# Other weights for a simulated instruction order, and an output mixing done as one product

### What does this kernel compute?

```python
# layer 0, for each token
xp = x @ w_in + b_in
h = gelu(bn(depthwise3x3(x)))
offset, mask = h @ w_off + b_off, softmax(h @ w_msk + b_msk)   # 4 groups x 9 taps
y = dcn_core(xp, offset, mask) @ w_out + b_out                 # bilinear gather, then the mixing
x = x + gamma1 * layer_norm(y)
x = x + gamma2 * layer_norm(gelu(x @ w_fc1 + b_fc1) @ w_fc2 + b_fc2)
# layer 1, tokens of one image, j < i
t = tanh(f[:, :, None, :] + g[:, None, :, :] + b1)             # 16 features per pair (i, j)
scores = einsum('bija,a->bij', t, w2[:, 0]) + b2[0]
e = exp(scores) * tril
x = x + (e / sum(e)) @ ln(x)
# then: 64 experts, each takes its top 8 tokens of each image, MLP 128-512-128, scatter-add
```

### Which lines change?

The constants of the scheduler get other values. `simulate` gives each engine a time of its own between the end of a step and the moment at which another engine may use it, and `lasts` multiplies the lengths by a factor for each engine. `turn` writes the 64 x 64 quarters of y into chain_ps in such places that all 128 channels lie on the partitions, so that `mix` is one 128 x 128 product with w_out instead of four with halves of it; two of the four quarters are transposes, and two are products with the identity. The signal front_over may be given in a `sample` step of the last image as well.

```diff
@@ -200,15 +200,21 @@
 
 DUE_BLOCKS = 24.6
 EARLY_BANKS = 4
-CHAIN_URGENT = 2
-SAMPLE_URGENT = 1
-READY = 1.3
-SHARE = (1.75, 8, 33)
-CHAIN_BEGIN = 0.8
-HANDOFF = 0.1
+CHAIN_URGENT = 1.552
+SAMPLE_URGENT = 0.73
+READY = 1.715
+SHARE = (1.639, 8.23, 34.917)
+CHAIN_BEGIN = 0.671
+HANDOFF = 0.383
+TENSOR_HANDOFF = 0.308
+TENSOR_STRETCH = 1.25
+SCALAR_STRETCH = 1.044
+VECTOR_STRETCH = 1
 DMA_US = 2.3
 TABLE_US = 1.3
 GATHER_US = 1.25
+HANDOFFS = {"sp": DMA_US, "pool": DMA_US, "pe": TENSOR_HANDOFF}
+STRETCH = {"act": SCALAR_STRETCH, "dve": VECTOR_STRETCH}
 CHAIN = ("turn", "mix", "turn_mid", "hidden", "mlp_out", "turn_norm", "keys")
 CHAIN_AT = (.0, .1, .27, .37, .5, .75, .85)
 LATE_SIDE = ("u_turn", "u_pool", "u_last", "e_hid", "e_turn", "e_out", "c_mix")
@@ -241,6 +247,12 @@
 
 
 def lasts(engine, step):
+    if engine == "pe":
+        return TENSOR_STRETCH * tensor_lasts(step)
+    return STRETCH.get(engine, 1) * other_lasts(engine, step)
+
+
+def other_lasts(engine, step):
     what = step[0]
     if (engine, what) in LASTS:
         return LASTS[engine, what]
@@ -252,13 +264,20 @@
     w = chunk_width(tiles)
     if what == "unit":
         return w * .00079 + .19
-    if what == "score":
-        return w * .0018 + .1
     if what == "exp":
         return w * .00079 + .25
+    return .14 * len(tiles[4 * step[3]:4 * step[3] + 4]) + .2
+
+
+def tensor_lasts(step):
+    what = step[0]
+    if ("pe", what) in LASTS:
+        return LASTS["pe", what]
+    tiles = chunks_of(step[1])[step[2]]
+    if what == "score":
+        return chunk_width(tiles) * .0018 + .1
     q = step[3]
-    turned, summed = len(tiles[4 * q:4 * q + 4]), len(tiles[4 * q - 4:4 * q]) if q else 0
-    return .15 * turned + .32 * summed + .1 if engine == "pe" else .14 * turned + .2
+    return .15 * len(tiles[4 * q:4 * q + 4]) + .32 * (len(tiles[4 * q - 4:4 * q]) if q else 0) + .1
 
 
 def due_times():
@@ -430,7 +449,7 @@
     def begin(n, engine, step, at, end):
         nonlocal serial
         events.append((end, serial, "free", engine, n, step))
-        events.append((end + (DMA_US if engine in ("sp", "pool") else HANDOFF), serial + 1, "done", engine, n, step))
+        events.append((end + HANDOFFS.get(engine, HANDOFF), serial + 1, "done", engine, n, step))
         serial += 2
 
     known = set(todo)
@@ -739,7 +758,7 @@
         w_in = views.take(C)
         w_par = views.take(2 * PARAMS).rearrange("p (h c) -> p h c", h=2)
         b_par = views.take(PARAMS)
-        w_out = sb("w_out", [P, 2, C])
+        w_out = sb("w_out", [P, C])
         w_fc1 = sb("w_fc1", [C, HID])
         w_fc2 = sb("w_fc2", [P, HID // P, C])
         rows = sb("rows", [P, 2 * C])
@@ -1386,6 +1405,8 @@
                     if isinstance(n, int) and n == images - 1 and i == NBAND - 1:
                         v.sem_inc(front_over, 1)
                 elif what == "sample":
+                    if isinstance(n, int) and n == images - 1 and i == 0 and (n, ("weights", NBAND - 1)) not in lasts_["dve"]:
+                        v.sem_inc(front_over, 1)
                     slot = gather_slot(i)
                     g, tt = divmod(i, BAND_SUBS)
                     each = 16 * SAMPLES
@@ -1820,16 +1841,18 @@
 
                     wait(sampled, n, min(2 * i + 1, NSUB - 1))
                     wait(keys_copied, n, i - 1)
-                    turn(chain_ps[:, :P], y[:, b].rearrange("p a b -> p (a b)"), P).then_inc(y_turned.sem, 1)
+                    nc.tensor.sem_inc(pe_step, 1)
+                    for half in range(2):
+                        rows_ = slice(half * SUB, (half + 1) * SUB)
+                        for s in range(2):
+                            last = mm(chain_ps[rows_, s * SUB:(s + 1) * SUB], y[rows_, b, s], ident[rows_, rows_],
+                                      is_transpose=half == 0, start=True, stop=True)
+                    last.then_inc(y_turned.sem, 1)
                 elif what == "mix":
                     r = blk_rows(i)
                     wait(y_copied, n, i)
                     nc.tensor.sem_inc(pe_step, 1)
-                    for s in range(r // SUB):
-                        part = slice(s * SUB, (s + 1) * SUB)
-                        for half in range(2):
-                            last = mm(chain_ps[part, :C], chainT[part, half * SUB:(half + 1) * SUB], w_out[part, half],
-                                      start=half == 0, stop=half == 1)
+                    last = mm(chain_ps[:r, :C], chainT[:, :r], w_out[:], start=True, stop=True)
                     last.then_inc(mixed.sem, 1)
                 elif what == "turn_mid":
                     r = blk_rows(i)
@@ -2092,7 +2115,6 @@
     off = f("L0_conv_w_off").reshape(C, 2, 2 * SAMPLES)
     msk = f("L0_conv_w_msk").reshape(C, 2, SAMPLES)
     b_par = np.concatenate([f("L0_conv_b_off").reshape(2, -1), f("L0_conv_b_msk").reshape(2, -1)], 1)
-    w_out = f("L0_conv_w_out").reshape(2, SUB, C).transpose(1, 0, 2)
     chan = ["b_in", "dw_b", "bn_g", "bn_b", "bn_m", "bn_v"]
     affine = ["ln1_g", "ln1_b", "gamma1", "ln2_g", "ln2_b", "gamma2"]
     w1 = f("L1_attn_W1")
@@ -2108,7 +2130,7 @@
         "w_in": f("L0_conv_w_in"),
         "w_par": np.concatenate([off, msk], 2),
         "b_par": np.repeat(b_par, SUB, 0),
-        "w_out": np.concatenate([w_out, w_out], 0),
+        "w_out": f("L0_conv_w_out"),
         "w_fc1": f("L0_conv_w_fc1"),
         "w_fc2": f("L0_conv_w_fc2").reshape(HID // P, P, C).transpose(1, 0, 2),
         "rows": np.tile(np.concatenate([f("L0_conv_b_out"), f("L0_conv_b_fc2")])[None], (P, 1)),
```

### What did one profiled run look like?

One profiled execution on the slowest core, in us unless ns is written; L12 is line 12 of the kernel. 1 busy time (PEld: TensorE's weight loads), 2 busy tenths in 40 slices (PEclk: granted clock), 3 DMA queues, 4 the chain that ended last, 5 costly groups with the idle time before them and its releaser, 6 DMA issues.

```text
span 14968.2 us, 152204 instructions
## 1 busy us (share of the span) xinstructions
PE 7356.0 (49%) x45113; PEld 3731.0 (25%) x45113; DVE 6039.1 (40%) x17780; ACT 6782.8 (45%) x8224; POOL 6701.4 (45%) x7060
## 2 busy tenths in 40 slices
PE   3345553455534555445544455444554455534567
PEld 2222222222222222222222222222222222222234
DVE  4444334343443334443344333443334433444343
ACT  1245642465434554345533455235552356524464
POOL 4454444444444444444444444444444444444430
PEclk6577776677766777667766677667776677766677
DMA  2111111111111111111111111111111111222325
GB/s 63 50 47 36 34 41 49 43 33 36 42 48 41 35 36 44 46 41 32 37 44 47 40 32 41 44 48 37 33 39 44 48 36 32 60 61 64 98 59 162
DMA packets 453939, 712.03 MB, mean 48 GB/s; under 512 B 146577, under 2 KB 261137, under 8 KB 451473
## 3 DMA queue, kind: packets, MB, share of 16 engines
q0 software_dynamic: 225792, 462.87, 10.8%
q1 hardware_dynamic: 227312, 239.24, 5.0%
HBM read 595.58 MB, written 105.96 MB: 47 GB/s over the span
## 4 chain that ended last, share of the span: by engine, by line
another core or an unknown queue 34%; issue 16%; DVE 15%; PE 14%; ACT 13%; DVEq 6%; DMA 1%; SPq 0%; ACTq 0%
ACT tanh L1705 11%; PE score_ps L1873 6%; DVEq L1234 5%; DVE pool_mem L1399 3%; DVE newton L1268 2%; PE value_ps L1902 2%; DVE rstd L1270 2%; PE side_ps L1805 1%; PE turn_ps L1774 1%; DVE bst L1275 1%; PE chain_ps L1842 1%; DVE y L1402 1%; DVE expoT L1468 1%; DVE mv L1277 1%
## 5 line engine op out<-in xcount | busy, mean ns | idle before, releaser
L1705 ACT ACTIVATE tanh<-key_rep,query 128x896 f32<-128x896 f32 (+7 forms) x6400 | 5547.5, 951 | 3918.3 <-remote 1265.2
L1215 POOL DMA_INDIRECT pool_mem<-patches_odd,pool_mem x3528 | 3350.6, 950 | 3953.4 <-DVE y L1402 2928.0
L1215 POOL DMA_INDIRECT pool_mem<-patches_even,pool_mem x3528 | 3350.6, 950 | 3879.1 <-DVE y L1402 2775.9
L1873 PE MATMUL score_ps<-tanh,score_w 128*32 128x512 f32 (+3 forms) x24320 | 3565.6, 636 | 1814.8 <-ACT tanh L1705 918.0
L1873 PEld LDWEIGHTS score_ps<-tanh,score_w 128*32 128x32 f32 x24320 | 864.6, 125 | 3939.3 <-issue 2756.1
L1902 PE MATMUL value_ps<-values,expoT 128*128 128x129 f32 (+1 forms) x5200 | 1020.2, 344 | 516.8 <-issue 364.6
L1399 DVE TENSOR_TENSOR pool_mem<-pool_mem 128x384 f32<-128x384 f32 x2352 | 1135.5, 551 | 48.2 <-issue 46.9
L1715 ACT ACTIVATE expo<-score_ps,tiny 128x896 f32<-128x896 f32 (+9 forms) x416 | 384.2, 924 | 1509.1 <-remote 829.3
L1902 PEld LDWEIGHTS value_ps<-values,expoT 128*128 128x128 f32 (+1 forms) x5200 | 886.0, 245 | 632.4 <-issue 462.6
L1402 DVE TENSOR_REDUCE y<-pool_mem 128x64 f32<-128x2304 f32 x392 | 1000.8, 2553 | 64.9 <-issue 36.7
L1774 PE MATMUL turn_ps<-ident,expo 128*128 128x128 f32 (+1 forms) x2632 | 585.0, 348 | 729.3 <-DVE expoT L1468 391.3
(11 more groups left out here) (166 smaller groups left out, 6197.6 us busy)
## 6 DMA issues: line engine op xcount, KB each, us to landing
pool_mem<-in_weight SPq DMA_DIRECT2D x64, 1024.0 KB, 9.2
pool_mem<-patches_even,pool_mem POOLq DMA_INDIRECT x3528
pool_mem<-patches_odd,pool_mem POOLq DMA_INDIRECT x3528
patches_even<-pool_mem SPq DMA_DIRECT2D x104, 256.0 KB, 2.0
patches_odd<-pool_mem SPq DMA_DIRECT2D x104, 256.0 KB
pool_mem<-in_x SPq DMA_DIRECT2D x56, 224.0 KB
x_tok<-in_x SPq DMA_DIRECT2D x192, 64.0 KB
x_d<-x SPq DMA_DIRECT2D x192, 64.0 KB
```

The source lines that it names most:

```text
L1215: pool.indirect_dma_start(gathered[:, b, j * 4 * CG:(j + 1) * 4 * CG], None, patches_flat[int(odd)], bass.IndirectOffsetOnAxis(ap=index[:, ...
L1705: nc.scalar.activation(tanh[:, TANH_AT[ui][0]:TANH_AT[ui][1]], key_rep[:, lo:lo + w], ACT.Tanh, bias=query[:, col:col + 1]).then_inc(tanh_ ...
L1873: last = mm(score_ps[32 * col:32 * col + 32, ci % 2, lo:hi], score_w[:, place], tanh[:, TANH_AT[ui][0] + lo:TANH_AT[ui][0] + hi], start=pl ...
```

### How fast was the old version?

| | |
|---|---|
| time, median of 3 runs | 14947.96 us (14919.37 to 14956.61) |
| profiled execution | 14970.19 us, span 14968.2 us |
| granted TensorE clock, mean | 0.698 of full speed |
| TensorE matmul busy | 7356.0 us, 49%, 45113 instructions |
| TensorE weight load busy | 3731.0 us, 25% |
| VectorE busy | 6039.1 us, 40% |
| ScalarE busy | 6782.8 us, 45% |
| GpSimd busy | 6701.4 us, 45% |

### What was expected?

No engine sets the time; the chain that ended last gives 34% to waits without a releaser, 16% to issue. 14,948 - 200 us of hidden waits, mixing 0 to 30 either way, gives about 14,750 us, 8 in 10 between 14,380 and 15,060.

### Did it help?

Run time stayed within half a per cent, up by 0.3%.

| | before | after |
|---|---|---|
| time, median of 41 runs each | 14942.7 us (14893.92 to 14991.62) | 14990.89 us (14938.66 to 15034.24) |
| ratio | | 1.003, 95% interval 1.0023 to 1.0037 |
| span of the profiled execution | 14968.2 us | 15003.3 us |
| granted TensorE clock, mean | 0.698 | 0.700 |

The kernel is 0.3% slower. The first fence is from the page of the kernel after, its busy times and the chain that ended last; they answer to the earlier trace rows.

The account below looks back on a forecast made before the run.

Parts of the forecast that it names:

- Nothing in the diff makes TensorE's stops rarer; the order only changes who waits through them: TensorE's score products, idle gaps of 1.3 to 2.0 us before each: stops stay as frequent, other work then lies behind them.
- 4% of 5,090 us of unexplained waits is hidden, 200 us: Chain that ended last: if 4% of its 5,090 us of waits without a releaser is hidden, 200 us go.
- READY 1.3 to 1.715 leaves 31 us more room between keys and tanh: Between a block's keys and first tanh: 1.3 to 1.715 blocks, 31 us more room, as long as the longest stop shown.
- Priorities that put chain and sampling later cost 1 us per block, 15,150 us: Keys or gather slots come late for ScalarE and GpSimd; 1 us more per block gives 15,150 us; slower overall 0.24.
- The mixing is near zero: TensorE's turn and mix, per block: gives 0 to 30 us either way; even 0.5 us per block would be 100 us.

### Why was the prediction wrong?

It said 14,750 us (14,380 to 15,060), faster with a chance of 0.64. The time went from 14,942.7 to 14,990.9 us, ratio 1.003 (1.0023 to 1.0037). The time lies in the range, the direction is wrong: 200 us of gain were forecast, and 48 us of loss were measured.

**The main cause.** The new order shortens each image in the loop and leaves more attention behind at the end, and the second outweighs the first. Six images in the loop took 102 us less (1,818 to 1,801 us each). But the first tanh of an image now comes 408 us after the first sampling of that image (the first VectorE sum of its gathered corners) instead of 224; this distance is called the lag. Inside the loop it overlaps with the next image. After the last image nothing overlaps it: from the last sampling to the last tanh, called the drain, ScalarE worked 267 us instead of 151, busy 265 of them, which is +116 us. The first image took 24 us more. With -6 us in the sampling of the last image and +3 us after the last tanh that is +35 us, the whole difference of the two profiled spans.

What makes the drain is shown by taking the scheduler's new durations back. The scheduler now reckons TensorE 25% and ScalarE 4.4% slower (the stretches), and reckons 0.3 to 0.4 us instead of 0.1 from the end of a step to its use elsewhere (the handoffs). All with the new priorities, lag and drain are 224 and 154 us with neither, 244 and 182 with the handoffs alone, 335 and 254 with the stretches alone, 408 and 267 with both. So the stretches make most of it; which of the two factors does was not tried. With the stretches set back to 1 and all else kept, the kernel took 14,852.65 us, faster than both (0.994 of the kernel before, 0.9921 to 0.9958). With the loop kept and only the lists of the first and last image made without stretches, the drain was still 248 us: most of it goes with the repeated order.

The drain is the largest term of the difference between before and after, but not a price that must lose. The kernel with the stretches alone has a drain of 254 us and is the fastest of all (14,817.53 us), since an image of its loop takes 1,789 us and the last image's sampling 1,693; the one with its end lists made without stretches, drain 248 us, took 14,888.5 us. Both are faster than the kernel before.

**Nothing in the diff makes TensorE's stops rarer; the order only changes who waits through them.** They did not get rarer, but the order does change them. TensorE's weight loads of the score products sat idle 3,527 us with no releaser, 2,756 before; the longest such wait grew from 20.7 to 44.4 us, and the share of unexplained waits in the chain that ended last grew from 34% to 37%. It is not the mixing (2,689 us with the old order and the new mixing) and not the priorities (2,696 us with the old durations): each kernel with new durations has 3,237 us or more. The faster kernels have more of them than the kernel before, too: 3,621 us with the stretches at 1 and 3,369 us with the handoffs at 0.1.

**4% of 5,090 us of unexplained waits is hidden, 200 us.** This is the term that failed. The 4% had no row behind it. The loop gave 102 us, half of that, and nothing shows that these are hidden stops, since the unexplained waits grew. And the sum had no term for the two ends, where what the loop defers must be done alone: that term measured +116 us at the last image, with 24 us more before image 1. Cutting the trace of the kernel before at these marks would have shown that such an end exists: in its 151 us after the last sampling ScalarE is busy 150.76.

**READY 1.3 to 1.715 leaves 31 us more room between keys and tanh.** Wrong mechanism. With the new priorities and the old durations the lag stayed at 224 us, and an image got 16 us longer (14,987.36 us in all, 1.0022). In the code the due times only rank steps that are ready. With the same priorities the lag goes from 224 to 408 us by the durations alone.

**Priorities that put chain and sampling later cost 1 us per block, 15,150 us.** The way to the other side was half right: the priorities alone cost 16 us per image, 0.64 us for each of 25 blocks. But the durations gave back more in the loop: from 1,834 us an image with the priorities alone to 1,808 with the handoffs added, 1,789 with the stretches added, 1,801 with both. In the whole time the priorities alone are as slow as the kernel after (1.0022 against 1.0030), by another way: six images 95 us longer, with the old drain and a last sampling 66 us shorter. So they may have a part in the loss; the old priorities with the new durations were not run.

**The mixing is near zero.** Right. The old order with the new mixing took 14,958.48 us, 1.0008 of the kernel before (0.9996 to 1.0019), with the same loop and the same drain. TensorE is busy 0.16 us more per block: eight instructions of 317 ns became two of 351, but the one transpose of 367 ns became six of 256.

**What stays open.** Stretches and handoffs each help and together do not: 14,853 us with the handoffs alone, 14,818 with the stretches alone, 14,991 with both. Against the stretches alone, both together lose 12 us for each of six images, 68 us in the last image's sampling (1,761 against 1,693), 34 us before image 1 and 13 us in the drain, and win 15 in the rest. Why the last image's sampling takes about 1,695 us in three of the new orders and 1,761 in this one was not isolated; making the end lists without stretches brought it only to 1,750. One thing that goes with it in the traces: of the stops of TensorE's score weight loads with no releaser, 12 are longer than 12 us with both (293 us together), against 6 (105 us) with the handoffs alone, 2 (39 us) with the stretches alone and 7 (138 us) before. A list scheduler may turn a small change of a duration into another order everywhere, and no run here follows one such decision. Nor is it shown why TensorE stops: the prediction took it for TensorE's own instructions coming late. The Trainium skill, in "Runtime: NRT & Kernel Launch", section "Instruction fetch mechanics", says that a sequencer streams its program in 16 KiB blocks over a DMA queue of its own and that crossing a block is "mostly hidden". The page of the profile lists an instruction queue of 377 packets and 6.18 MB (16 KB each), the same before and after, so the trace agrees on the size of the blocks. Its transfers do not fall on the stops: of the 913 stops over 1 us of the kernel after, 64 overlap with a transfer of this queue or of the page's second instruction queue (454 packets), and 129 would if the transfers lay at chance (the mean of 20 shifts of the stops by up to 300 us). So blocks on their way do not explain the bulk of the stops; what does stays open.

### What carries over to other kernels?

A software pipeline has two numbers, the period and the distance between its stages. A new order is judged by both: here 17 us less per period was worth 102 us over six images, and with 184 us more distance came 116 us more at the end, once. Cut the trace at the stage marks (first of each image, last of each stage) before reading any sum over the span; the busy times on the page of this case move by less than a per cent of the span, the cuts show +24, -102, -6, +116, +3.

Inflating durations in a scheduler is not neutral: here it moved the attention later, and the backlog was paid where the overlap ends. It can still pay: on top of the new priorities the stretches alone cost 100 us of drain and won 45 us for each of six images. Test each group of constants by itself and in pairs on the chip; here, together with the new priorities, the handoffs alone were a gain of 0.6% and the stretches alone of 0.8% against the kernel before, and both together a loss of 0.3%.

### What did the runs show of the hardware?

TensorE's score products stop more often while GpSimd's gathers run. Where one score product follows another on TensorE in the loop, the two start 0.367 us apart on the mean while gathers run (pauses of GpSimd under 1 us counted in) and 0.142 us apart while none do, in the kernel after (6,117 and 11,440 pairs); before, it was 0.243 and 0.148 us (7,218 and 10,236 pairs). The median is 7 ns in all four, so the difference is made by stops: 10% of the pairs are over 1 us apart under gathers and 1.8% without (627 and 202), against 5% and 1.5% before (366 and 152). That is a coincidence in time; no run took the gathers away.

In the drain, where no gathers run and TensorE's matmuls are busy 133.15 of 151 us before and 221.59 of 267 us after, the granted clock is 0.91 and 0.93 of full speed (0.97 without the stretches), near the higher of its two levels, 2.4 GHz; in the loop, where they are busy 49% and 50% of the time, it averages 0.70, between the two levels. A load of ScalarE's function table takes 1,283 ns. The Trainium skill, in "ScalarE: Activation LUTs", section "What ACT_TABLE_LOAD costs", has the same figure for the load. The new order needs 443 of them instead of 469, 26 x 1.283 = 33 us less work for ScalarE in the whole run, the larger part of the 57 us by which its busy time fell (6,782.8 to 6,725.6 us).
